# First layer of an eight-core kernel: another order of the work of its first steps

## The edit

The order of the stages in the lists of PE, ScalarE, VectorE and GpSimd is changed for the first steps. On PE `b_pre(1)` takes the place of `delta_pre(2)` ahead of the loop, `y(0)` comes first, then `delta_pre(2)`; `y(1)` and the transpose of chunk 0 come ahead of `b_pre(2)`, and `delta_pre(3)` and `delta_pre(4)` both stand in step 2, behind `y(2)` and `k_pre(0)`. On ScalarE softplus(2) stands behind the squares of chunk 0, the copy of the turned chunk 0 has a place of its own early in step 1, softplus(3) and softplus(4) end step 2 (ahead of the first tanh), and h_hi of part 2 comes behind the first relu. On VectorE h_lo of part 2 comes behind `square_k` and the two mixes of step 3. `exp_delta` gets a second buffer. The eight later matrices are sent in two pieces, three ahead of x_in[3] and five behind x_in[4], and GpSimd sends `expert_select` in step 5 instead of ahead of the loop.

```diff
 SQ = {n: i for i, n in enumerate(SQUARES)}
-EARLY = 2
+EARLY, LATE = 2, 5
 STK = 3 * HID + 4
...
         acol = sb("a_columns", [P, 6])
-        absd, expd = (sb(n, [P, CH]) for n in ("abs_delta", "exp_delta"))
+        absd, expd = sb("abs_delta", [P, CH]), two("exp_delta")
         delta = sb("delta", [P, NU, CH])
...
             "gram_mm", "x2_turned", "x2_copied", "gram_out"))
-        bp_ready, sel_in = sem("bp_step"), sem("select_in")
+        bp_ready, sq_late, sel_in = sem("bp_step"), sem("squares_late_in"), sem("select_in")
         normed_late = sem("normed_late")
...
             e.dma_start(m["cols"][:, :], t["cols"]).then_inc(cols_in, 16)
-            e.dma_start(m["sq"][:, EARLY:, :], t["squares"][:, EARLY:, :]).then_inc(sq_in, 16)
+            e.dma_start(m["sq"][:, EARLY:LATE, :], t["squares"][:, EARLY:LATE, :]).then_inc(sq_in, 16)
             for u in range(2, NU):
                 e.dma_start(xT[:, u * UTOK:(u + 1) * UTOK], t["xT"][:, u * UTOK:(u + 1) * UTOK]).then_inc(x_in[u + 1], 16)
+            e.dma_start(m["sq"][:, LATE:, :], t["squares"][:, LATE:, :]).then_inc(sq_late, 16)
             e.dma_start(m["bp"][:, :], t["bp"].broadcast_to([P, P])).then_inc(rows_in, 16)
...
                 e.wait_ge(normed1, TT * (NCH - 1 + c))
+                e.wait_ge(sq_late, 16)
                 e.matmul(Y[c][:, :], sq("Wv"), m["x2T"][:, c * CH:(c + 1) * CH], start=True, stop=True).then_inc(raw_mm, 1)
...
             y_x(0, 0)
-            delta_pre(2)
+            b_pre(1)
             e.wait_ge(wst_ready, 5)
...
             steps([
-                (3, r_pre), (("later", 5), b_pre), (("part", 0, 19), raw_v), (("part", 1, 0), b_pre),
-                (("part", 1, 19), raw_v), (("part", 2, 1), b_pre), (0, y), (("part", 3, 0), delta_pre), (3, value),
-                (("part", 4, 1), delta_pre), (1, turn_x1), (("part", 0, 21), turn_weights), (2, k_pre), (6, gram),
-                (6, turn_x2)
+                (3, r_pre), (("later", 5), b_pre), (("part", 0, 19), raw_v), (("part", 1, 19), raw_v), (0, y),
+                (("part", 2, 0), delta_pre), (3, value), (1, turn_x1), (("part", 2, 1), b_pre),
+                (("part", 0, 21), turn_weights), (2, k_pre), (("part", 3, 2), delta_pre), (("part", 4, 2), delta_pre),
+                (6, gram), (6, turn_x2)
             ])
...
                 e.wait_ge(s_abs, i + 1)
-                if i > 1:
-                    e.wait_ge(s_delta, i)
-                e.activation(expd[:, at], absd[:, at], ACT.Exp, scale=-1.0).then_inc(s_exp, 1)
+                need(e, s_delta, i - 1)
+                e.activation(expd[i % 2][:, at], absd[:, at], ACT.Exp, scale=-1.0).then_inc(s_exp, 1)
 
...
                 e.wait_ge(s_exp, i + 1)
-                e.activation(expd[:, at], expd[:, at], ACT.Ln, bias=1.0).then_inc(s_ln, 1)
+                e.activation(expd[i % 2][:, at], expd[i % 2][:, at], ACT.Ln, bias=1.0).then_inc(s_ln, 1)
 
...
 
-            def copy_x1(c, p):
+            def copy_x1_early(_):
+                copy_x1(0, 0, True)
+
+            def copy_x1(c, p, early=False):
+                if early != (c == 0):
+                    return
                 e.wait_ge(x1_turned, c + 1)
...
             exp_pos(0)
-            soft_abs(2)
-            soft_exp(2)
             exp_neg(1)
-            soft_ln(2)
             exp_pos(1)
             steps([
-                (3, tanh_r), (("part", 4, 2), softplus), (0, squares), (("later", 2), h_high),
-                (("part", 2, 2), h_high), (("part", 3, 0), softplus), (1, copy_x1), (("later", 4), exp_neg),
-                (2, relu_k), (("part", 2, 1), exp_pos), (5, norm2), (("part", 2, 0), exp_neg), (6, copy_x2),
-                (("later", 4), exp_pos), (0, norm1), (("part", 0, 21), copy_weights)
+                (3, tanh_r), (("part", 0, 1), copy_x1_early), (0, squares), (("part", 2, 0), softplus), (("later", 2), h_high),
+                (1, copy_x1), (("part", 2, 1), exp_neg), (("later", 4), exp_neg), (2, relu_k), (5, norm2), (6, copy_x2),
+                (("later", 4), exp_pos), (("part", 2, 2), h_high), (0, norm1), (("part", 2, 1), exp_pos),
+                (("part", 3, 2), softplus), (("part", 4, 2), softplus), (("part", 0, 21), copy_weights)
             ])
...
                 e.wait_ge(s_ln, i + 1)
-                e.tensor_tensor(delta[:, u, at], delta[:, u, at], expd[:, at], ALU.add).then_inc(s_delta, 1)
+                e.tensor_tensor(delta[:, u, at], delta[:, u, at], expd[i % 2][:, at], ALU.add).then_inc(s_delta, 1)
 
...
 
+                e.wait_ge(sq_late, 16)
                 for at, src in ((slice(1, 4), m["wrows"][:, :, :]), (slice(4, 5), sq("Wp"))):
...
             decay_b(1)
-            soft_max(2)
             shifted_early(1)
             state_sums(1)
-            soft_add(2)
             state_early(1)
+            soft_sum(2)
             decay_sums(2)
...
             steps([
-                (("scan", 4), decay_b), (("part", 2, 3), h_low), (("part", 0, 5), center_bp),
-                (("scan", 5), decay_sums), (3, square_k), (2, mix), (4, stats2), (("part", 0, 20), center_late),
-                (("part", 2, 0), shifted_early), (("later", 2), h_low), (("part", 2, 2), state_early),
-                (("part", 4, 2), soft_sum), (3, gate), (("part", 3, 1), soft_sum),
-                (("scan", 3), state_sums), (3, residual)
+                (("part", 2, 1), decay_b), (("later", 4), decay_b), (("part", 0, 5), center_bp),
+                (3, square_k), (2, mix), (("part", 2, 3), h_low), (("part", 3, 3), soft_sum), (("scan", 5), decay_sums), (4, stats2),
+                (("part", 4, 3), soft_sum), (("part", 0, 20), center_late), (("part", 2, 1), shifted_early),
+                (("later", 2), h_low), (("part", 2, 2), state_early), (3, gate), (("scan", 3), state_sums), (3, residual)
             ])
...
             e.tensor_copy(m["identb"][:, :], sq("ident")).then_inc(ident_cast, 1)
-            e.dma_start(m["sel"][:, :, :], t["select"]).then_inc(sel_in, 16)
+            def load_select(_):
+                e.dma_start(m["sel"][:, :, :], t["select"]).then_inc(sel_in, 16)
+
             e.wait_ge(edges_set, EDGES)
             steps([
+                (("part", 0, 5), load_select),
                 (6, root2), (1, root1), (2, difference), (("later", 2), state),
...
             ])

```

## The computation

```python
# scan block, x is (32, 256, 128), hidden size 32
delta = softplus(x @ Wdelta + bdelta)
A_bar_log = delta * -softplus(A)
B_bar = delta * (x @ Wb + bb)
A_log_cum = clip(cumsum(A_bar_log, axis=1), -20, 20)
B_shift = B_bar * exp(-shifted(A_log_cum))
h = exp(A_log_cum) * cumsum(B_shift, axis=1)
x1 = layernorm(x + h @ Wc + bc + x @ Wd + bd)
# feed-forward block
xr, xk = (mu * x1 + (1 - mu) * x1_prev for mu in (mu_r, mu_k))
x2 = layernorm(x1 + sigmoid(xr @ W_r.T) * (square(relu(xk @ W_k.T)) @ W_v.T))
# the second layer: spiking attention whose q, k and v are normalised over all tokens, then routed experts
```

## Baseline

| what | value |
|---|---|
| median of the timed runs | 217.18 us (215.41 to 218.35) |
| the profiled execution's own time | 218.22 us |
| its span, slowest core (core 6) | 216.4 us |
| spans of the eight cores | 209.6 to 216.4 us |
| PE busy | 194.5 us (90%) |
| DVE busy | 162.8 us (75%) |
| ACT busy | 144.1 us (67%) |
| POOL (GpSimd) busy | 121.7 us (56%) |
| one transfer to `h_stacked`, issue to landing | 2.0 us (median, 64 KB) |
| eight matrices, 512 KB, issue to landing | 11.5 us |
| first layer ends, second begins | about 127 us |

### One profiled run, no edit

One profiled execution on the slowest core, in us unless ns is written; L12 is line 12 of the kernel. 1 busy time (PEld: TensorE's weight loads), 2 busy tenths in 40 slices (PEclk: granted clock), 3 DMA queues, 4 the chain that ended last, 5 costly groups with the idle time before them and its releaser, 6 DMA issues. The chain is left out here.

```text
span 216.4 us, 3920 instructions; the slowest of 8 cores (209.6 to 216.4 us)
## 1 busy us (share of the span) xinstructions
PE 194.5 (90%) x1163; PEld 144.3 (67%) x1163; DVE 162.8 (75%) x451; ACT 144.1 (67%) x431; POOL 121.7 (56%) x153
## 2 busy tenths in 40 slices
PE   7365999996999999999999988999999899999990
PEld 6142677985879988899977865768787444554450
DVE  1376649999998899999989955756994445878934
ACT  3263689996979998899986868664999623331200
POOL 7362044489955989877665448832999311130302
PEclk9996799999699999999999999985999999999996
DMA  5999583400140002300000000000000089999001
GB/s 76 288 305 276 166 317 104 97 13 2 30 108 15 2 0 48 92 9 0 3 2 0 5 0 2 0 3 2 0 0 0 12 168 213 212 209 181 28 26 48
DMA packets 9475, 16.56 MB, mean 77 GB/s; under 512 B 1770, under 2 KB 5710, under 8 KB 8814
## 3 DMA queue, kind: packets, MB, share of 16 engines
q1 hardware_dynamic: 8944, 15.80, 29.1%
q0 software_dynamic: 112, 0.39, 1.1%
q10 hardware_dynamic: 398, 0.12, 0.2%
HBM read 13.69 MB, written 0.66 MB: 66 GB/s over the span
## 5 line engine op out<-in xcount | busy, mean ns | idle before, releaser
L1294 POOL TENSOR_TENSOR relu_sq<-relu 128x512 f32<-128x512 f32 x23 | 24.3, 1076 | 26.3 <-ACT relu L1238 26.2
L1238 ACT ACTIVATE relu<-bank 128x512 f32<-128x512 f32 x36 | 20.7, 597 | 16.9 <-PE bank L1135 16.7
L382 PE MATMUL bank<-squares,k_sq 128*128 128x128 f32 x128 | 17.9, 283 | 3.1 <-DVE k_sq L651 2.9
L503 ACT ACTIVATE x_tok<-bank,rstd 128x128 f32<-128x128 f32 x64 | 18.2, 368 | 3.2 <-issue 2.4
L769 POOL TENSOR_SCALAR var_eps<-square_sum 128x4 f32<-128x4 f32 x16 | 3.2, 201 | 29.7 <-ACT square_unused L495 29.7
L134 POOL TENSOR_TENSOR norm_rstd<-norm_var_eps,norm_power 128x4 f32<-128x4 f32 x16 | 18.8, 1175 | 2.0
L778 POOL TENSOR_TENSOR diff<-x_ch_sb 128x512 f32<-128x512 f32 x16 | 19.1, 1197 | 1.2 <-ACT x_ch_sb L509 1.2
L495 ACT ACTIVATE square_unused<-bank 128x128 bf16<-128x128 f32 x64 | 17.1, 303 | 3.1 <-PE bank L331 1.8
L1075 PE MATMUL bank<-x_hi,up_hi 128*128 128x512 f32 x36 | 18.9, 524 | 0.0
L149 ACT ACTIVATE x_tok<-z,norm_rstd 128x128 f32<-128x128 f32 x54 | 17.2, 397 | 1.9 <-POOL norm_rstd L134 1.9
L643 DVE SCALAR_TENSOR_TENSOR xk<-diff,channel_columns,x_ch_sb 128x512 f32<-128x512 f32 x16 | 14.8, 923 | 4.6 <-POOL diff L778 4.4
(11 more groups left out here) (225 smaller groups left out, 499.6 us busy)
## 6 DMA issues: line engine op xcount, KB each, us to landing
weights_wide<-combine_rows SPq DMA_DIRECT2D x10, 512.0 KB, 15.3
x_ch<-in_xT SPq DMA_DIRECT2D x3, 1024.0 KB, 14.2
h_stacked<-h_hi SPq DMA_DIRECT2D x24, 64.0 KB, 2.0
up_raw<-in_up SPq DMA_DIRECT2D x1, 1152.0 KB, 23.2
dn<-in_dn SPq DMA_DIRECT2D x1, 1152.0 KB, 25.4
x_ch<-in_xT SPq DMA_DIRECT2D x2, 512.0 KB, 7.0
h_stacked<-h_lo SPq DMA_DIRECT2D x12, 64.0 KB, 2.0
squares<-in_squares SPq DMA_DIRECT2D x1, 512.0 KB, 11.5
```

What stands on the lines that cost most here:

```text
L382: last = e.matmul(VP[:, k * P:(k + 1) * P], k2[p][:, k * P:(k + 1) * P], sq("W_v"), start=True, stop=True)
L503: e.activation(x1k[c % 3][:, k, :], Y[p][:, k * P:(k + 1) * P], ACT.Copy, scale=rstd1[p][:, k:k + 1]).then_inc(normed1, 1)
L1238: e.activation(r[g % NR][:, :], U[g % 3][:, :], ACT.Relu).then_inc(s_r, 1)
L1294: e.tensor_tensor(h2[g % NH][:, :], r[g % NR][:, :], r[g % NR][:, :], ALU.mult).then_inc(s_h2, 1)
```

## A guess before measuring

The prediction took TensorE to bound the first layer once it runs. Recovering 4.95 us less about 0.8 us nets 4.1 us; with 1.6 us at 50 to 60 us that is 5.7 us, giving 211.5 us, range 207.5 to 216.

## Measured

Change in run time: +2.2%.

| | before | after |
|---|---|---|
| median of the timed runs | 216.72 us (6 runs) | 220.86 us (6 runs) |
| ratio, 95% interval | | 1.0218 (1.017 to 1.0267) |
| the profiled execution's own time | 218.22 us | 218.20 us |
| spans of its eight cores | 209.6 to 216.4 us | 211.3 to 216.4 us |
| their mean | 212.4 us | 214.1 us |

The account below looks back on a forecast made before the run.

Parts of the forecast that it names:

- After 60 us TensorE is the bound, so what it loses earlier is never won back: First layer, 60 to 80 us: TensorE is busy all 20 us at full clock, so time saved earlier arrives at the end.
- TensorE stands idle 2.64 us for x, and the new order fills it: Behind y(0), delta_pre(3) waits 2.64 us for x until 19.69 us; y(1) placed earlier gives TensorE work through the gap.
- With work in the gap the clock has no cause to fall: After the wait for x, full clock would save 1.50 us on the projections and 0.81 us on y_x(1).
- I give back 0.8 us for short new waits: New TensorE waits on the transposes of chunk 0 and chunk 1 cost about 0.8 us, leaving net 4.1 us.
- VectorE gets its first mixes 6 us sooner and reaches 50 us with less behind it, worth 1.6 us: At 50 to 60 us, TensorE idles 2.06 us at clock 0.83; VectorE's earlier mixes were to gain 1.6 us there.
- The strongest way to the other side is h_lo arriving late: In y(4), late h_lo idles TensorE some 3 us, then half clock another 3; VectorE stays full at 50 us: 218 us.

## Review

### Why the prediction was wrong

**The outcome and its cause.** The forecast was 211.5 us, 5.7 us faster; the changed kernel is 2.2% slower (220.86 against 216.72 us). The cause is the new order of work, and the larger part of the loss comes through TensorE's clock: in the new order TensorE sits at half clock (a granted clock of 0.50) for 19.0 us per core instead of 13.0. With the order alone changed the kernel took 1.0117 of the time before (1.0024 to 1.0209), with the transfers alone moved 0.9895. The two do not multiply to 1.0218, so the gain of the transfers does not carry over into the new order. In the four timed runs of the changed kernel that the ratio goes by, a core takes 215.6 us on average, one of the kernel before (from the ten runs beside the experiments) 211.9 us. TensorE's mean clock is 0.956 against 0.969, which gives the 19.0 and 13.0 us. Within each kernel a core's span grows by about 0.36 us for each us at half clock, so the 6.0 us more are worth 2.2 us, some 60% of the 3.6 us; at equal clock 1.3 us is left (212.2 against 210.9 us). The metric takes the slowest of eight cores: in each of those four runs that core has a clock of 0.944, and it takes 219.0 us on average, where the slowest core before takes 215.6. That the clock is a cause, and not only goes along with the loss, shows when it is raised: with four dummy matmuls in two waits at the start, and nothing else, the changed kernel's half-clock time fell to 12.1 us per core and its time to 1.0038 of the kernel before (0.9988 to 1.0088), although at equal clock it takes 0.7 us more.

**"After 60 us TensorE is the bound, so what it loses earlier is never won back": right in the main.** In seven of the nine kernels traced the time from y(3), the fourth chunk, to the last k projection is 80.7 to 81.3 us, whatever was changed ahead of it (79.8 and 82.3 us in the others). So most of the effect is in when y(3) starts: at 34.6 us before and at 35.5 us after in the profiled executions, whose cores differ by 1.7 us of span on average.

**"TensorE stands idle 2.64 us for x, and the new order fills it": right that it is filled, but mis-sized, and paid for elsewhere.** TensorE is idle 0.06 to 0.36 us between 15 and 20 us on the eight cores, and the second chunk's h part starts at 19.6 us instead of 23.4 us. But 2.64 us was the wait of the slowest core; the mean idle time of the eight cores in that window was 1.33 us. The three transfers' new places shorten it without any new order, to 0.50 us. And the 3.8 us by which the second chunk is early are gone by the fourth, which starts 0.9 us late: delta_pre(3) and b_pre(2), which stood ahead of y(1), now stand behind y(2) and y(1).

**"With work in the gap the clock has no cause to fall": this is the step that failed.** The forecast took the half clock at 20 to 25 us as the price of that one wait, booked 2.3 us for it, and put all other time at half clock at nothing. On the slowest core before, the clock fell at 17.9 us, less than 1 us after TensorE had run out of work and before most of that wait had passed; on five of the eight cores it had fallen already at 8.7 to 10.5 us, after the waits ahead of y(0), which the change leaves in place. After the change it still fell on all eight, first at 7.5 to 21.0 us. What the new order altered is how long it then stays low. In the traces no spell before was longer than 10.2 us. The changed kernel has one of 17.1 us on one core, and with the order alone three cores have 13.7, 17.1 and 20.5 us. In these long spells TensorE is busy 4.8 to 5.0 us of each 5: y(0), y(1) and y(2) stand close together and run at half speed, 2.46 us for the eight matmuls of h instead of 1.44. Two separate fills brought the clock back. Five dummy matmuls between y(0) and the first k projection, with the start left alone, brought the half-clock time from 19.0 to 11.5 us per core and the mean clock to 0.973, but the time only to 1.0127 (1.007 to 1.0184), since at equal clock that kernel takes 1.8 us more. The four dummies at the start gave 0.972 and 1.0038. So the start and the stretch behind it both have a part in the low clock, and these runs do not say how much each has. The Trainium skill, "TensorE: Matmul & The Clock Gate", section What's actually happening, says that the throttled state is the default and activity releases it; by that rule the dummies should raise the clock, and they do. The traces also show 17.1 us at 0.50 with TensorE busy 4.79 to 4.94 us of each 5, so the busy share of the profile did not tell that the clock would stay low. Which property of the stretch keeps it low is not shown.

**"I give back 0.8 us for short new waits": too small.** On two cores of equal clock TensorE's waits up to 60 us rose from 7.7 to 9.0 us in sum: x fell by 2.3 us, while waits for the first mix (1.0 us), for the weights of y (1.0 us), for h and the normalised chunk (0.5 us) came in, and the waits for k_sq, the squares that VectorE hands to TensorE, grew by 1.1 us. Over all eight cores of the two profiled executions the sum stays at 7.7 us per core: 2.1 us less for x, and 2.1 us of other waits. So even without the clock the new order bought no time there.

**"VectorE gets its first mixes 6 us sooner and reaches 50 us with less behind it, worth 1.6 us": it did not happen.** The first mix starts at 27.3 us instead of 28.2 us on those two cores, and at 28.4 instead of 29.5 us as a mean of eight, so about 1 us sooner and not 6. VectorE is nearly full from 45 to 60 us in both (14.9 us busy before, 14.4 us after). The two waits for k_sq took 2.2 and 1.3 us after, 0.4 and 2.1 us before; as a mean of the eight cores their sum is 2.6 us before and 2.9 us after. So the term of 1.6 us was no gain but a loss of 0.3 to 1.1 us. Moving one softplus earlier, or 1.2 us of VectorE work out of the way, mostly passed the wait on to the next mix or k_sq (3.5 and 3.1 us in sum on the core looked at).

**"The strongest way to the other side is h_lo arriving late": it did not happen.** TensorE waited for h_stacked on none of the eight cores after. The forecast had a slower end, 218 us, but for another reason.

**What stays open:** what makes up the 1.3 us at equal clock (the waits listed are of that size on two cores, but not in the mean of eight); why order and transfers do not add up; and whether the place of delta_pre(2) matters. With delta_pre(2) put back ahead of the loop the time was 1.0041 (0.9979 to 1.0103) at a clock of 0.963, which fits neither an effect of the start alone nor one of the stretch behind it.

### What to carry to other kernels

Read the granted clock and the waits on every core before pricing a wait: the slowest core of one execution shows a bad draw, not the mean. When TensorE sits at half clock at the start, look at when the clock fell on each core before booking the half clock as the price of one wait, and do not take a full busy share for a sign that the clock will rise: here a stretch stood at 0.50 for 17.1 us with TensorE busy over 95% of it. Look at when the first stage starts behind which both orders have done the same work; a stage that starts early ahead of it may only have traded places. Split a change of order and a change of transfers before judging either; here the transfers alone gained 1%, the order alone lost about as much, and both together lost 2.2%.

### What was not expected of the hardware

The same program on eight cores draws very different clocks in one execution: 0.951 to 0.989 in the profiled one after, with spans of 211.3 to 216.4 us. Half clock over a pipelined stretch costs 0.36 us of span per us (0.27 to 0.38 over the kernels measured), less than the half that a fully bound TensorE would lose. Some cores (three of eight after, two before) have another spell of 6.8 us at 143 to 144 us, in the second layer, which no change touched.
